# Maxima and cross-attention scores in 64-row halves of the array

### Which function is being tuned?

```python
# xa: 16 heads of 16, 64 keys; xb is the same without the bias and without the 1 + in the sum
scores = jnp.einsum('bhqd,bhkd->bhqk', Q, K) * scale
dist = (query_pos[:, :, None] - key_pos[:, None, :]).astype(scores.dtype)
scores = scores - slopes[None, :, None, None] * dist[:, None, :, :]
scores = jnp.where(mask[:, None, :, :] == 0, -jnp.inf, scores)
e = jnp.exp(scores - jnp.max(scores, axis=-1, keepdims=True))
attn = e / (1.0 + jnp.sum(e, axis=-1, keepdims=True))
# sa: 16 heads of 16, N = 1025 with a global token in front, blocks of 64
blk = jnp.arange(N) // 64
mask = blk[:, None] >= blk[None, :]
attn = jnp.einsum('bhqd,bhkd->bhqk', q, k) * scale
attn = jax.nn.softmax(jnp.where(mask[None, None], attn, -jnp.inf), axis=-1)
```

### What was edited?

The maxima of self-attention use three of the six products and the mask, 64 rows; heads 0 and 1 lie so in the lower half of the array's rows, heads 2 and 3 in the upper, and a unit is a matmul for head q in one half and head q + 2 in the other, into two PSUM banks, with the wide tiles cut in two column ranges. The scores for the exponentials still use all six products. The loads of queries, keys and masks become twice as many DMAs of half the size (24 instead of 12 for queries and keys), and the way back of the maxima two DMAs. In cross-attention the scores of a tile are four matmuls of 64 rows by 256 columns, alternating between the halves, and the bias of xa four of 2 rows by 256 columns, for which positions and slopes are held at partitions 0 and 64 and their tiles are cleared first. The group loops of both cross-attentions are written out.

```diff
+def unrolled_pairs(eng, turns, body):
+    for g in range(turns):
+        body(g, g // 2, g % 2, min(g, 2), g == turns - 1)
...
-            peeled_pairs(pe, NG, turn)
+            unrolled_pairs(pe, NG, turn)
...
-                for c in range(KC):
-                    keys = kblk[:, j, c] if type(j) is int else kblk[:, bass.ds(j, 1), c][:, 0]
-                    last = pe.matmul(ps_s[s % 2][:, c], qT[:, p, c, tile], keys, start=True, stop=not first)
-                    if first:
-                        b = bias[:, j, 8 * c:8 * c + 8] if type(j) is int else bias[:, bass.ds(j, 1), 8 * c:8 * c + 8][:, 0]
-                        last = pe.matmul(ps_s[s % 2][:, c], posf[:, p, tile], b, start=False, stop=True)
+                H = P // 2
+                strips = [(c, r, slice(H * r, H * r + H), slice(256 * c, 256 * c + 256)) for c in range(KC) for r in range(2)]
+                for c, r, rows, to in strips:
+                    keys = kblk[rows, j, c, 4 * r:4 * r + 4]
+                    last = pe.matmul(ps_s[s % 2][:, r, to], qT[rows, p, c, tile], keys, start=c == 0, stop=not first and c == 1,
+                                     skip_group_check=True)
+                if first:
+                    for c, r, rows, to in strips:
+                        rows = slice(H * r, H * r + 2)
+                        last = pe.matmul(ps_s[s % 2][:, r, to], posf[rows, p, tile], bias[rows, j, 8 * c + 4 * r:8 * c + 4 * r + 4],
+                                         start=False, stop=c == 1, skip_group_check=True)
...
+    LEAD = 3
+    N_LOADS = 16 * (4 * len(Q_ROWS) + 2)
...
+    def of_lead(self, g):
+        return slice(0, self.HALF) if g < 2 else slice(self.HALF, P)
...
         for j, (zq, zk) in enumerate(zip(self.Q_ROWS, self.K_ROWS)):
-            sp.dma_start(self.qs[HD * j:HD * (j + 1), s], self.q_v[zq, s, b]).then_inc(self.loaded[s], 16)
-            sp.dma_start(self.ks[HD * j:HD * (j + 1), s, :, 0:N1], self.k_v[zk, b, s]).then_inc(self.loaded[s], 16)
+            for r in range(2):
+                heads = slice(2 * r, 2 * r + 2)
+                row = self.HALF * (r if j < self.LEAD else 1 - r) + HD * (j % self.LEAD)
+                sp.dma_start(self.qs[row:row + HD, s, heads], self.q_v[zq, s, b][:, heads]).then_inc(self.loaded[s], 16)
+                sp.dma_start(self.ks[row:row + HD, s, heads, 0:N1], self.k_v[zk, b, s][:, heads]).then_inc(self.loaded[s], 16)
...
-            m_units += [((g, g + 1), t, w) for g in range(0, R, 2)] if w <= 512 else [((g,), t, w) for g in range(R)]
-        m_units.append((tuple(range(R)), CH, 1))
+            cuts = (0, w) if w <= 512 else (0, w // 2, w)
+            m_units += [(q, t, z, cuts[z], cuts[z + 1]) for z in range(len(cuts) - 1) for q in range(2)]
+        m_units.append((None, CH - 1, 2, S, N1))
...
-                dve.tensor_tensor(neg[:, :, CH - 1], neg[:, :, CH - 1], negx[:], ALU.min).then_inc(neg_done, 1)
+                dve.tensor_reduce(neg[:].rearrange("p g t -> p (g t)"), neg3[:].rearrange("p z r q t -> p (r q t) z"), axis=AX.X,
+                                  op=ALU.min).then_inc(neg_done, 1)
...
-                        last = pe.matmul(ps_m[i % 2][:, a + j, 0:hi - lo], qs[0:KM, s, g, t * P:(t + 1) * P], ks[0:KM, s, g, lo:hi],
-                                         start=True, stop=True)
+                for g in range(R) if q is None else (q, q + 2):
+                    rows, a = tiles.of_lead(g), g % 2 if q is None else 0
+                    last = pe.matmul(ps_m[i % 2][:, g // 2, a:a + hi - lo], qs[rows, s, g, t * P:(t + 1) * P], ks[rows, s, g, lo:hi],
+                                     start=True, stop=True)
```

More of the change, by code:

```diff
@@ L434, in cross_attention @@
         if first:
[L435 to L440, removed]
+            PR = P // 2 + 2
+            slope = pl.sb("slope", [PR, 2, NH])
+            posi = pl.sb("posi", [PR, 2, G], I32)
+            posf = pl.sb("posf", [PR, 2, G])
+            kposi = pl.sb("kposi", [PR, B, S2], I32)
+            kposf = pl.sb("kposf", [PR, B, S2])
+            bias = pl.sb("bias", [PR, B, NH, S2])
+            unused = pl.sem("unused")
             zero = pl.sb("zero", [P, D])
@@ L464, in cross_attention @@
             pl.sem(n) for n in names)
-        n_consts = 16 * (10 if first else 12)
-        n_loads = 16 * (3 if first else 2)
+        n_consts = 16 * 12
+        n_loads = 16 * (4 if first else 2)
         pl.start()
@@ L478, in load @@
                 if first:
-                    sp.dma_start(posi[0:1, p], q_pos[:, bass.ds(g * G, G)]).then_inc(loaded[p], 16)
+                    for r in range(0, P, P // 2):
+                        sp.dma_start(posi[r:r + 1, p], q_pos[:, bass.ds(g * G, G)]).then_inc(loaded[p], 16)
             sp.dma_start(ct[:], ctxT.rearrange("b p c r k -> p b c r k")).then_inc(consts, 16)
@@ L484, in _ @@
             if first:
-                sp.dma_start(slope[:], slopes).then_inc(consts, 16)
-                sp.dma_start(kposi[:].rearrange("p b k -> p (b k)"),
-                             k_pos.rearrange("b k -> (b k)")[None].to_broadcast([2, B * S2])).then_inc(consts, 16)
+                sp.wait_ge(unused, 4)
+                for r in range(0, P, P // 2):
+                    sp.dma_start(slope[r:r + 2], slopes).then_inc(consts, 16)
+                    sp.dma_start(kposi[r:r + 2].rearrange("p b k -> p (b k)"),
+                                 k_pos.rearrange("b k -> (b k)")[None].to_broadcast([2, B * S2])).then_inc(consts, 16)
                 for p in range(2):
-                    sp.dma_start(posi[:, p], pos_rows).then_inc(pos_init[p], 16)
-                    sp.wait_ge(pos_init[p], 17)
+                    for r in range(0, P, P // 2):
+                        sp.dma_start(posi[r:r + 2, p], pos_rows).then_inc(pos_init[p], 16)
+                    sp.wait_ge(pos_init[p], 33)
             else:
@@ L526, in turn @@
                     load(g + 2, p)
-            peeled_pairs(sp, NG, turn)
+            unrolled_pairs(sp, NG, turn)
             for p in range(2):
@@ L536, in _ @@
         def _(pool):
+            if first:
+                pool.memset(slope[:], 0.0).then_inc(unused, 1)
+                pool.memset(kposi[:], 0.0).then_inc(unused, 1)
+                pool.memset(posi[:], 0.0).then_inc(unused, 1)
             norm.gpsimd_start(pool)
@@ L578, in turn @@
                     penalty(g + 1, j + p, 1 - p)
-            peeled_pairs(pool, NG, turn)
+            unrolled_pairs(pool, NG, turn)
             divide(NG * SUB - 1, SUB - 1)
@@ L638, in turn @@
                         copy_outputs(g - 1)
-            peeled_pairs(act, NG, turn)
+            unrolled_pairs(act, NG, turn)
             for s in (2, 3):
@@ L669, in _ @@
                 for b in range(B):
-                    dve.tensor_tensor(bias[:, b], kposf[:, b, None, :].to_broadcast([2, NH, S2]),
-                                      slope[:, 1].to_broadcast([2, NH, S2]), ALU.mult).then_inc(bias_done, 1)
+                    dve.tensor_tensor(bias[:, b], kposf[:, b, None, :].to_broadcast([PR, NH, S2]),
+                                      slope[:, 1].to_broadcast([PR, NH, S2]), ALU.mult).then_inc(bias_done, 1)
                 for b in range(B):
                     dve.wait_ge(bias_done, 1 + b + 1)
-                    dve.tensor_tensor(bias[:, b], bias[:, b], slope[:, 0].to_broadcast([2, NH, S2]), ALU.add).then_inc(bias_added, 1)
+                    dve.tensor_tensor(bias[:, b], bias[:, b], slope[:, 0].to_broadcast([PR, NH, S2]), ALU.add).then_inc(bias_added, 1)
             dve.wait_ge(v_laid, 1 + B)
@@ L724, in turn @@
                         scale_rows(g - 2, j - 1, p)
-            peeled_pairs(dve, NG, turn)
+            unrolled_pairs(dve, NG, turn)
             finish(NG * SUB - 1, SUB - 1)
@@ L778, in products @@
                     for w in range(4):
-                        last = pe.matmul(ps_g[32 * w:32 * w + 32, c], vnow[:, 4 * c + w], eT[:, p, 4 * c + w], start=True, stop=True)
+                        last = pe.matmul(ps_g[32 * w:32 * w + 32, c], vnow[:, 4 * c + w], eT[:, p, 4 * (w // 2) + 2 * c + w % 2], start=True, stop=True)
                     last.then_inc(o_ready, 1)
@@ L1730 @@
     Q_ROWS, K_ROWS = (0, 0, 1, 1, 0, 2), (0, 1, 0, 1, 2, 0)
-    KR = len(Q_ROWS) * HD
     NBLK = 16
-    KM = KR + NBLK
-    N_MASKS = 16 * 2
-    N_LOADS = 16 * (2 * len(Q_ROWS) + 2)
+    HALF = P // 2
+    LEAD = 3
+    N_MASKS = 16 * 7
+    N_LOADS = 16 * (4 * len(Q_ROWS) + 2)
     def __init__(self, nc, ctx, q_parts, k_parts, v, mask_q, mask_k):
@@ L1739, in __init__ @@
         self.mask_q, self.mask_k = mask_q, mask_k
-        self.qs = ctx.enter_context(nc.sbuf_tensor("sl_qs", [self.KM + 1, R, R, S], BF16))
-        self.ks = ctx.enter_context(nc.sbuf_tensor("sl_ks", [self.KM + 1, R, R, N1 + 3], BF16))
+        self.qs = ctx.enter_context(nc.sbuf_tensor("sl_qs", [P, R, R, S], BF16))
+        self.ks = ctx.enter_context(nc.sbuf_tensor("sl_ks", [P, R, R, N1 + 3], BF16))
```

(87 more changed lines are left out.)

### What did one profiled run look like?

One profiled execution on the slowest core, in us unless ns is written; L12 is line 12 of the kernel. 1 busy time (PEld: TensorE's weight loads), 2 busy tenths in 40 slices (PEclk: granted clock), 3 DMA queues, 4 the chain that ended last, 5 costly groups with the idle time before them and its releaser, 6 DMA issues. The chain is left out here.

```text
span 2366.3 us, 35670 instructions
## 1 busy us (share of the span) xinstructions
PE 1982.5 (84%) x11472; PEld 1192.0 (50%) x11472; DVE 1331.7 (56%) x2184; ACT 884.0 (37%) x1846; POOL 546.0 (23%) x487
## 2 busy tenths in 40 slices
PE   7968999949999999949689889899995758776597
PEld 4543434438887888845423333333332434444486
DVE  2335667645653444754476666667651546887344
ACT  1101333326443444212236666566662004333243
POOL 0001544420073002743110000000001216666000
PEclk8766989969999999979869988999997669888799
DMA  2223123233264333535874453544302330110221
GB/s 78 80 66 116 40 69 94 70 108 112 71 210 141 103 106 103 162 112 156 226 95 60 52 70 50 65 55 55 42 11 71 121 94 23 41 40 18 75 71 54
DMA packets 193924, 200.42 MB, mean 85 GB/s; under 512 B 41909, under 2 KB 168713, under 8 KB 193509
## 3 DMA queue, kind: packets, MB, share of 16 engines
q1 hardware_dynamic: 183652, 172.09, 30.5%
q0 software_dynamic: 6656, 16.80, 2.3%
q10 hardware_dynamic: 3456, 9.44, 1.3%
HBM read 121.45 MB, written 76.69 MB: 84 GB/s over the span
## 5 line engine op out<-in xcount | busy, mean ns | idle before, releaser
L2089 ACT ACTIVATE sa_pT<-sa_ps_x 128x512 f32<-128x512 f32 (+4 forms) x832 | 346.3, 472 | 221.5 <-PE sa_ps_x L2156 212.9
L2110 DVE TENSOR_REDUCE sa_neg<-sa_ps_m 128x1 f32<-128x576 f32 (+4 forms) x320 | 314.6, 1008 | 67.2 <-PE sa_ps_m L2138 63.1
L2156 PE MATMUL sa_ps_x<-sl_qs,sl_ks 113*128 113x512 bf16 (+4 forms) x832 | 238.5, 345 | 27.2 <-ACT sa_pT L2089 9.1
L2138 PE MATMUL sa_ps_m<-sl_ks,sl_qs 112*128 112x512 bf16 (+3 forms) x832 | 223.3, 356 | 28.1 <-DMA sa_ident<-in_ident 20.1
L2170 PE MATMUL sa_ps_o<-sa_pT,sa_v 128*32 128x256 f32 (+9 forms) x3072 | 206.7, 342 | 4.7 <-ACT sa_pT L2089 1.6
L2138 PEld LDWEIGHTS sa_ps_m<-sl_ks,sl_qs 112*128 112x128 bf16 x832 | 69.0, 104 | 170.8 <-issue 72.0
L2108 DVE TENSOR_REDUCE sa_neg<-sa_ps_m 128x2 f32<-128x384 f32 (+2 forms) x96 | 77.2, 824 | 121.3 <-PE sa_ps_m L2138 121.2
L2156 PEld LDWEIGHTS sa_ps_x<-sl_qs,sl_ks 113*128 113x128 bf16 x832 | 73.7, 102 | 134.2 <-ACT sa_pT L2089 69.6
L2069 POOL COPY sa_v<-sl_vin 128x576 f32<-128x576 f32 x16 | 10.7, 669 | 484.4 <-DMA sl_vin<-values 484.0
L1447 PE MATMUL ff_ps_h<-ff_xS_high,ff_w_high 128*128 128x512 f32 x256 | 103.6, 405 | 9.3 <-DVE ff_xS_low L1199 9.2
L2170 PEld LDWEIGHTS sa_ps_o<-sa_pT,sa_v 128*32 128x32 f32 (+1 forms) x3072 | 62.2, 109 | 82.5 <-issue 75.1
(11 more groups left out here) (320 smaller groups left out, 4380.0 us busy)
## 6 DMA issues: line engine op xcount, KB each, us to landing
sl_ks<-keys SPq DMA_DIRECT2D x96, 128.1 KB
sl_qs<-queries SPq DMA_DIRECT2D x96, 128.0 KB
sorted_in<-xa_zero SPq DMA_DIRECT2D x8, 1152.0 KB, 5.6
ff_late<-sorted_in SPq DMA_DIRECT2D x71, 128.0 KB, 2.2
sorted_out<-ff_late SPq DMA_DIRECT2D x71, 128.0 KB, 1.7
ff_xr<-rows SPq DMA_DIRECT2D x16, 512.0 KB, 4.8
ff_late<-in_ff_up ACTq DMA_DIRECT2D x12, 512.0 KB, 4.1
queries<-si_parts SPq DMA_DIRECT2D x24, 256.0 KB
```

What stands on the lines that cost most here:

```text
L2089: act.activation(pT[:, k % 2, g, 0:hi - lo], ps_x[:, (x_after[k] + g) % NB_X, 0:hi - lo], ACT.Exp, scale=0.25).then_inc(exped, 1)
L2110: dve.tensor_reduce(neg[:, gs[0], t:t + 1], buf[:].rearrange("p a n -> p (a n)")[:, 0:w], axis=AX.X, op=ALU.max, negate=True).then_inc(m_d ...
L2138: last = pe.matmul(ps_m[i % 2][:, a + j, 0:hi - lo], qs[0:KM, s, g, t * P:(t + 1) * P], ks[0:KM, s, g, lo:hi], start=True, stop=True)
L2156: last = pe.matmul(to[:, 0:hi - lo], ks[:, s, g, c * P:(c + 1) * P], qs[:, s, g, lo:hi], start=True, stop=True)
```

### How fast was the old version?

| what | value |
|---|---|
| median of three runs | 2360.14 us |
| profiled execution, span | 2368.04 us, 2366.3 us |
| TensorE busy, of the span | 1982.5 us, 84% |
| VectorE busy | 1331.7 us, 56% |
| ScalarE busy | 884.0 us, 37% |
| GpSimd busy | 546.0 us, 23% |
| mean granted TensorE clock | 0.871 |

### What was expected?

TensorE was taken as the busiest engine in the three changed stages, about level with VectorE in the second cross-attention. The terms summed as 2360 - 60 - 42 - 10 + 2 = 2250 us, range 2180 to 2300.

### What happened to the run time?

Faster: a run takes 3.3% less time than it did.

2283.82 us (median of four runs, 2278.46 to 2288.84) against 2359.55 us before (now of four runs too): ratio 0.9674, 95% interval 0.9637 to 0.971, 76 us less.

| stretch | before, us | after, us |
|---|---|---|
| first cross-attention, first score matmul to last store | 203.0 to 506.0 = 303.0 | 205.1 to 449.4 = 244.3 |
| projections ahead of self-attention, first to last copy of the values (si_vs) | 1079.8 to 1164.6 = 84.8 | 1023.8 to 1103.0 = 79.2 |
| self-attention, 15 turns, from one turned-back maximum to the last | 1211.2 to 1763.1 = 551.9 | 1147.7 to 1691.6 = 543.9 |
| second cross-attention, first score matmul to last store | 1957.6 to 2205.9 = 248.3 | 1886.5 to 2117.9 = 231.4 |

The account below looks back on a forecast made before the run.

Parts of the forecast that it names:

- 60 us for self-attention: Self-attention: half of TensorE's time for maxima is 77 us; with imperfect overlap and VectorE holding up, 60 us saved.
- 42 of 85 us: First cross-attention: halved scores and bias save 85 us at best; VectorE lets 42 us of it through.
- about two thirds: First cross-attention: VectorE's share of the time before, taken to rise to 81% in a stage of some 290 us.
- Forecast 10 us: Second cross-attention: VectorE is near its limit, so 10 us of the array's saving shows.
- 77 us for half of these maxima: Self-attention: 20,224 columns a turn take about 10.3 us, in 15 of 16 turns beside other work; half is 77 us.
- The strongest way to the other side: Self-attention and cross-attentions: row halves don't overlap and switching drains the array, 0.1 us each, giving 2420 us; slower: 0.04.
- The small terms: Written-out loops save a little at branches and cost code loading; doubled loads and clearing at the start: about 2 us net cost.

Follow-up runs that it names:

- short reductions: VectorE's maxima of self-attention taken over the first quarter of their columns, every matmul kept: 2230.11 us on the kernel after, 2322.69 us on the kernel before.

### Why was the prediction right, and where it was wrong?

The forecast was 2250 us, 110 less, with a range of 2180 to 2300; measured were 2283.82 us, 76 less. Direction and range held. That the time lies inside the range is partly luck: of the three terms the largest, 60 us for self-attention, fell away in the stretch that it was counted for, and the cross-attentions gave 72 us instead of 52 and made up for a part of it.

**Main cause.** TensorE bounded the first cross-attention (busy 59.02 of 60 us) and stood level with VectorE in the second (47.51 and 48.37 of 60), and scores and bias now run as pairs of 64-row matmuls, each with 256 columns, in both halves of the array at once. In the first, the time of one tile's scores and bias fell from 4.22 to 2.13 us, as an estimate 67 us in 32 tiles, in the second that of the scores from 1.72 to 1.06 us. With the new cross-attentions alone and self-attention as before, the kernel took 2290.44 us against 2362.92 us: 72 of the 76 us. The loops written out alone gave 6 us (2354.22 against 2359.91 us).

**First cross-attention: right in mechanism, too small.** The forecast let 42 of 85 us through, with VectorE rising to 81% of the time. The stage went from 303.0 to 244.3 us, 59 us; in the other traces of kernels with the change it takes up to 251 us, so 52 to 59. VectorE is at 197 of 243 us, just that 81%. The step that was off is the share before: the forecast read "about two thirds" and took off less than that allows: two thirds of its 290 us rising to 81% are 51 us, and from the measured 198 of 300 us they are 55, not 42. The forecast also missed that bias and scores alternated: a bias matmul of 2 rows between score matmuls of 128 rows made each step 1.05 us, while two scores in a row take 1.72 us together, 0.86 each. The change puts all scores of a tile ahead of all biases, so as an estimate 0.4 of the 2.09 us saved in a tile come from fewer such changes (four before, two after, 0.2 us each) and the rest from the halves. No run has the new order without the halves.

**Second cross-attention: right in mechanism, too small.** Forecast 10 us, 248.3 to 231.4 us in the traces, some 17, loops included (11 to 17 over all traces); VectorE could still rise from 48.37 to 51.83 of 60 us.

**Self-attention: wrong.** Self-attention runs 16 turns, each of one batch and four heads; in 15 of them TensorE computes the scores for the next turn's maxima beside other work. The forecast took 77 us for half of these maxima and counted 60 of them. The 15 turns take 543.9 us with the change, and 542.0 and 542.1 us in the runs that changed the cross-attentions alone and their loops alone (551.9 in the profile before): no gain. Two steps failed. The smaller is the size of what is halved: four maxima of 512 columns were taken at 1.04 us, the length of their row to the end of the last matmul. They start at 1502.19, and the next matmul, in the next row, 0.87 us later:

```profile
1503.06 0.39 PE L2156 MATMUL sa_ps_x<-sl_qs,sl_ks 113*128 113x257 bf16 x2
```

At that price half of a turn's 20,224 columns is 64 us in 15 turns, not 77. The larger is the price of a pair of half-array matmuls: halving the columns was taken to halve the time, and only a general loss from overlap was allowed for. The pairs do overlap (two of 512 columns in 0.33 us, of which 0.213 are columns), but each change between a matmul of half the array and one of the whole adds about 0.11 us: two scores take 0.54 us ahead of a half-array pair and 0.43 ahead of a full maximum, and two pairs in a row pay it once (0.35 us for two of 288 columns, 0.46 for two alone). A turn of the kernel after has 81 changes of shape instead of 45, so 36 more, as an estimate 4.0 us; the columns saved are half of 20,224, 4.2 us at 2.4 GHz. By this estimate 0.2 us a turn are left. Measured with VectorE's maxima cut to a quarter of their columns on both kernels, which also holds the clock of both at 0.96 to 0.97, halving TensorE's part is worth 16 us in 15 turns (519.2 to 503.1 us), 1.1 a turn; the estimate and this measurement don't meet exactly, but both are far from 60.

The Trainium skill, TensorEngine Tiling (Array Packing), Key Properties, says that a change of the tiling mode drains TensorE. The trace agrees, with about 0.11 us at each change, and shows that the weight load ahead of the new shape starts only with its matmul, where in a run of one shape it starts 0.21 us earlier, under the matmul ahead. The strongest way to the other side that the forecast named had just this cost, at 0.1 us for each pair, but only for the case that halves don't overlap; here they overlap and pay it, so that gain and cost stood nearly level in self-attention. In the cross-attentions four fp32 halves follow each other, so that one change (0.2 us) stands against 0.86 us saved, and in the first the number of changes fell as well.

**The small terms: wrong in sign.** The forecast put the written-out loops, the doubled loads and the clearing at 2 us lost. The loops alone gave 6 us. And the change of self-attention did give something ahead of its turns: the projections, whose own instructions are the same, take 79.2 us from the first to the last copy of the values in all four traces of kernels with the smaller loads of queries, keys and masks, and 84.8 to 87.7 in the four without. TensorE's wait there for the layer's rows, before (1052 to 1175 us; us in total, times, longest):

```profile
PE si_ps_x L1923 <- DMA si_xr<-rows: 5.4, 2, 3.7
```

Without the smaller loads these waits are 5.4 to 7.3 us in the four traces, with them there is none. No run changed the loads alone.

**Why the turns don't show the 16 us.** Two things of the changed kernel, neither priced alone. VectorE: its maxima of wide rows (20 in a turn, four each of about 0.75, 0.89, 1.02, 1.16 and 1.22 us) sum to 20.2 us in a stretch of 23.1 us; before, the stretch was 23.9. The gaps are short (start, length, the gap ahead in brackets); the longest one, ahead of the last three, is 1.62 us:

```profile
1497.80 3.99 DVE L2154 TENSOR_REDUCE sa_neg<-sa_ps_m 128x2 f32<-128x832 f32 x4 [0.50 <-PE sa_ps_m L2179]
```

And the clock: at the end of a turn TensorE waits 0.52 and 0.90 us for VectorE's last maxima, works on small pieces, and its clock falls from 2.4 to 1.2 GHz, here for some 10 us. Windows of the kernel after (granted clock third from the end):

```profile
1476.50:1478.00 1.50, 0.60 (x8) 0.33 (x5) 0.80 (x4) 0.01 (x1) 0.00 (x0) 0.75 0.00 0
1478.00:1481.00 3.00, 2.88 (x47) 1.42 (x46) 0.27 (x1) 1.42 (x9) 0.00 (x0) 0.50 0.04 8
...
1484.00:1487.00 3.00, 3.00 (x14) 0.68 (x16) 1.60 (x3) 2.58 (x5) 0.00 (x0) 0.50 0.30 57
```

After the change this happens in every turn, and the clock stands at half for 128 of the 15 turns' 544 us; with self-attention as before for 69 to 80 us, and some turns pass without it, at 34.3 to 34.6 us against 34.9 and more. With short reductions on the changed kernel, turns without the fall took 32.1 to 32.3 us and turns with it, away from the ends of the loop, 32.9 to 34.6: 0.6 to 2.5 us each. Matmuls added between the turns held the clock at 0.98 and left the time at 2286.5 us, at a price of their own. How the 16 us divide between the two stays open; they hang together, as TensorE waits for VectorE where the clock falls.

### What carries over to other kernels?

Row halves are worth it where several half-array matmuls follow each other or each is long: set the columns saved against the price of every change of shape in the order that TensorE runs (here about 0.11 us in bf16 and 0.2 us in fp32), not against the column count alone, and put matmuls of one shape next to each other. A pair that is woven singly between full-array matmuls pays on both sides, some 0.22 us, as much as 512 bf16 columns. Take a matmul's price from its start to the start of the next, not from the length of its row. And read which engine consumes what the shortened engine makes: VectorE's reductions of these scores filled 20.2 of 23.9 us before, so there was never half of that stretch to win.

### What did the runs show that was not expected?

- Scores ahead of a product in column strips pay the same addition in both kernels (0.53 to 0.54 us for two of 512 columns, 0.43 ahead of full maxima): the kernel before already paid it at 45 changes a turn.
- The DMA engines' busy share in self-attention fell from 0.44 to 0.26 of the stage, though the DMAs for queries and keys were twice as many with half the bytes each, and the bytes per time were as before, 55 and 57 GB/s. In the turns it moved no end; in the projections ahead of them TensorE's wait for its rows was gone.
- The turns at the ends of the loop over batches, every fourth, are some 5 us longer in all kernels (37.8 us beside 32.1 to 34.6 with short reductions on the changed kernel), where the timeline before shows TensorE idle for 3.77 and 2.48 us with nothing that it waited for.
